# Value sums of two heads in one 32-row group of PSUM, in a two-layer decoder on one core

**Profiler page.** The page is one execution under the profiler, slowest core; times in us unless marked ns, Lnnn a source line. Parts: engine busy times, 40 slices in busy tenths (PEclk is TensorE's granted clock), DMA queues, the critical chain, the costliest instruction groups (busy, mean ns, idle before and its releaser), DMA issues.

```text
span 728.8 us, 14990 instructions
## 1 busy us (share of the span) xinstructions
PE 582.8 (80%) x4743; PEld 426.3 (58%) x4743; DVE 435.7 (60%) x1157; ACT 298.0 (41%) x679; POOL 239.4 (33%) x332
## 2 busy tenths in 40 slices
PE   3699996888988869898727998866999975675992
PEld 2344454566764649897515686643666753554991
DVE  4879886666765685456373465564555615577443
ACT  2585332255554315454203475631445451202660
POOL 6745513201010765253640113224000003271652
PEclk9889999999998999999768699995999995577997
DMA  9964988653400167532311000362553200013114
GB/s 285 308 131 131 285 239 229 151 128 89 121 5 1 40 212 240 160 93 69 76 27 35 1 1 1 100 157 76 137 124 84 69 2 0 0 49 97 34 35 133
DMA packets 87492, 75.71 MB, mean 104 GB/s; under 512 B 10456, under 2 KB 80752, under 8 KB 84512
## 3 DMA queue, kind: packets, MB, share of 16 engines
q1 hardware_dynamic: 82544, 66.80, 34.1%
q0 software_dynamic: 3296, 6.79, 3.2%
q10 hardware_dynamic: 1584, 1.26, 0.6%
HBM read 41.59 MB, written 32.98 MB: 102 GB/s over the span
## 4 chain that ended last, share of the span: by engine, by line
PE 50%; DVE 21%; issue 8%; DMA 6%; POOL 6%; ACT 5%; SPq 2%; DVEq 1%; POOLq 0%; ACTq 0%
PE ps L2326 5%; PE ps L1863 5%; PE ps L2196 4%; PE ps L2428 3%; PE ps L2161 3%; PE ps L2440 3%; PE ps L1827 3%; PE ps L2338 2%; PE ps L2180 2%; POOL xs_scr L839 2%; DMA f<-k_scr 2%; PE ps L2157 2%; ACT wa L1026 2%; PE ps L2014 2%; SPq L433 2%
## 5 line engine op out<-in xcount | busy, mean ns | idle before, releaser
L1445 DVE TENSOR_REDUCE negm<-ps 128x4 f32<-128x512 f32 x128 | 84.7, 688 | 55.7 <-PE ps L2161 53.3
L1026 ACT ACTIVATE wa<-ps 128x1024 f32<-128x1024 f32 x64 | 65.6, 1024 | 66.5 <-PE ps L2180 62.1
L2326 PE MATMUL ps<-nT,f 128*128 128x128 f32 x368 | 50.0, 280 | 3.8 <-DVE wb L1656 2.4
L2326 PEld LDWEIGHTS ps<-nT,f 128*128 128x128 f32 x368 | 45.6, 195 | 4.8 <-DVE wb L1656 3.0
L2196 PE MATMUL ps<-wa,f 128*32 128x128 f32 x1024 | 40.1, 283 | 5.0 <-ACTq L95 2.2
L710 POOL DMA_INDIRECT x_scr<-y_tok,selT x32 | 32.0, 1000 | 26.6 <-DVEq L1637 11.5
L1935 PE MATMUL ps<-identb 128*128 128x512 bf16 x100 | 34.1, 398 | 6.8 <-issue 2.7
L844 POOL DMA_INDIRECT y_scr<-f,stack x23 | 25.5, 1110 | 31.8 <-DVE f L1802 26.1
L2161 PE MATMUL ps<-stack 75*128 75x128 bf16 x352 | 35.5, 225 | 0.0
L2161 PEld LDWEIGHTS ps<-stack 75*128 75x128 bf16 x352 | 28.4, 101 | 12.2 <-issue 2.3
L1169 ACT ACTIVATE wa<-ps,rec 128x128 f32<-128x128 f32 x92 | 26.3, 368 | 17.6 <-PE ps L2428 17.5
(11 more groups left out here) (397 smaller groups left out, 1507.3 us busy)
## 6 DMA issues: line engine op xcount, KB each, us to landing
k_scr<-parts SPq DMA_DIRECT2D x48, 192.0 KB, 3.0
q_scr<-parts SPq DMA_DIRECT2D x48, 192.0 KB, 2.9
stack<-k_scr SPq DMA_DIRECT2D x11, 600.0 KB, 7.3
stack<-q_scr SPq DMA_DIRECT2D x11, 600.0 KB, 5.4
w_w<-in_w SPq DMA_DIRECT2D x2, 2048.0 KB
wb<-q_scr SPq DMA_DIRECT2D x5, 600.0 KB, 5.3
f<-k_scr SPq DMA_DIRECT2D x5, 600.0 KB, 7.1
x_scr<-sel SPq DMA_DIRECT2D x2, 1472.0 KB, 10.2
```

What stands on the lines that cost most here:

```text
L1026: link.release(act.activation(wa[:, u % 2, :], BF[u % 2], ACT.Exp, scale=SCALE), hWA.filled, hWA.at(stage, n * 4 + u), hB.freed)
L1445: v.tensor_reduce(negm[:, g4 * 4:g4 * 4 + 4, j], A[u % 2].rearrange("p (h k) -> p h k", h=4), AX.X, ALU.max, negate=True).then_inc(hA.free ...
L2326: last = mm(A[x % 2][:, c * S:(c + 1) * S], gu_of[x % NGU][:, c * S:(c + 1) * S], nT[:, k % 2, q * S:(q + 1) * S], start=True, stop=True)
```

**Timings so far.**

- median of 3 runs (range): 731.23 us (730.32 to 732.86)
- the profiled execution: its time, its span: 730.5 us, 728.8 us
- TensorE, VectorE, ScalarE, GpSimd busy: 582.8, 435.7, 298.0, 239.4 us
- mean granted TensorE clock: 0.898
- `ac0` (146.8 to 226 us), TensorE busy: 70.2 of 79.2 us
- four steps of `ac2` (535.4 to 581.6 us), TensorE busy: 44.8 of 46.2 us

**Computes.**

```
v = (values @ Wv.T).reshape(N, K, HEADS, HEAD_DIM)      # 16 heads of 8
k = (keys @ Wk.T).reshape(N, K, HEADS, HEAD_DIM)
q = (query @ Wq.T).reshape(N, Q, HEADS, HEAD_DIM)
att = jnp.einsum('nqhd,nkhd->nhqk', q, k)
att = jax.nn.softmax(att / np.sqrt(HEAD_DIM), axis=3)
out = jnp.einsum('nhqk,nkhd->nqhd', att, v).reshape(N, Q, EMBED)
return out @ Wo.T + bo
```

**Change tried.** Two heads now share a 32-row group. `v_batch` holds eight pairs of 32-column pieces per batch; in the first piece of a pair the head's nine columns stand in columns 0 to 8, in the second in columns 9 to 17, and all else is zero (the buffer is zeroed once per stage, L676, as it was). The second head's matmul adds to the first one's result. A batch then fills two pieces of 128 columns instead of four. `o_wide` moves to the first half of `w_wout`, a weight that is not read after the front, because `v_batch` now takes both rows of `f` that the two shared. VectorE reads the denominators and results by pair.

```diff
-        v_batch = [f[:, 4, j * 256:j * 256 + (H - 1) * VC + 32] for j in range(2)]
-        o_wide = f[:, 5, :]
+        v_batch = [f[:, 4 + j, :].rearrange("p (k s w) -> p k s w", k=H // 2, s=2) for j in range(2)]
+        o_wide = w["wout"][:, 0:2, :].rearrange("p c d -> p (c d)")
@@ copies (GpSimd)
-                    g.tensor_copy(v_batch[j][:, 0:H * VC],
-                                  vx[a][:, bass.ds(k, 1), :, :].rearrange("p o h c -> p (o h c)"))\
-                     .then_inc(hVB.filled, 1)
+                    pairs = vx[a][:, bass.ds(k, 1), :, :].rearrange("p o (k s) c -> p (o k) s c", s=2)
+                    g.tensor_copy(v_batch[j][:, :, 0, 0:VC], pairs[:, :, 0, :])
+                    g.tensor_copy(v_batch[j][:, :, 1, VC:2 * VC], pairs[:, :, 1, :]).then_inc(hVB.filled, 1)
@@ products_out (ScalarE)
-                    link.release(act.activation(o_wide, U, ACT.Copy), hOW.filled, hOW.at(stage, k), hU.freed)
+                    link.release(act.activation(o_wide, U[:, 0:2 * S], ACT.Copy), hOW.filled, hOW.at(stage, k), hU.freed)
@@ normalise_heads (VectorE)
-                    o = T.rearrange("p (h w) -> p h w", h=H)
-                    link(v.reciprocal(rec[:, :].unsqueeze(2), o[:, :, DH:VC]))
+                    o = T[:, 0:2 * S].rearrange("p (k w) -> p k w", k=H // 2)[:, :, 0:2 * VC].rearrange("p k (s c) -> p k s c", s=2)
+                    by_pair = rec[:, :].rearrange("p (k s) -> p k s", s=2).unsqueeze(3)
+                    link(v.reciprocal(by_pair, o[:, :, :, DH:VC]))
                     v.wait_ge(hO.freed, hO.at(stage, k))
-                    link.release(v.tensor_tensor(o_tok[:, j], o[:, :, 0:DH],
-                                                 rec[:, :].unsqueeze(2).broadcast_to([128, H, DH]), ALU.mult),
+                    link.release(v.tensor_tensor(o_tok[:, j].rearrange("p (k s) d -> p k s d", s=2), o[:, :, :, 0:DH],
+                                                 by_pair.broadcast_to([128, H // 2, 2, DH]), ALU.mult),
@@ values_sum (TensorE)
-                    for q in range(8):
-
-                        h = hh * 8 + q
-                        rows, cols = slice(h % 4 * 32, h % 4 * 32 + 32), slice(h // 4 * S, (h // 4 + 1) * S)
-                        last = mm(U[rows, cols], v_batch[j][:, h * VC:h * VC + 32], wa[:, u % 2, q * S:(q + 1) * S],
-                                  start=True, stop=True)
+                    for s in range(2):
+                        for k in range(4):
+
+                            q = 2 * k + s
+                            last = mm(U[k * 32:k * 32 + 32, hh * S:(hh + 1) * S], v_batch[j][:, hh * 4 + k, s, :],
+                                      wa[:, u % 2, q * S:(q + 1) * S], start=(s == 0), stop=(s == 1), skip_group_check=True)
@@ products_T (TensorE)
-                    transposes(stage, k, lambda c: o_wide[:, c * S:(c + 1) * S])
+                    pe.wait_ge(hT.freed, hT.at(stage, k))
+                    for c in range(2):
+                        last = tr(T[:, c * S:(c + 1) * S], o_wide[:, c * S:(c + 1) * S], ident[:, :])
+                    last.then_inc(hT.filled, 1)
```

**Forecast.** It took TensorE to bound `ac2`'s middle steps, while in `ac0` other engines end many waits. Savings of 4.0 us in `ac2` and 2.4 in `ac0` gave 6.4 off 731.23: 724.8 us, range 721.5 to 728.6 (8 in 10).

**After the run.** Faster: a run takes 0.6% less time than it did.

The changed kernel takes 725.7 us in the median (720.4 to 734.3, 20 runs), the kernel before 730.1 (724.3 to 734.9, 20 runs, taken beside it): a ratio of 0.994, 95% interval 0.991 to 0.997. The forecast was 724.8 in a range of 721.5 to 728.6. The gain is 4.5 us, 2.4 to 6.5 by the interval, where the sum had 6.4 off a median of 731.2. Ratios and their intervals leave out runs more than 1.5% above the fastest of their kernel and medians do not, so that a ratio can differ from the quotient of the medians.

The account below looks back on a forecast made before the run.

Parts of the forecast that it names:

- the sum: Whole kernel: 4.0 us in `ac2` plus 2.4 in `ac0`, 6.4 us off the median 731.23.
- the rival that only TensorE's own stretch pays: `ac0`'s savings all end in waits and only `ac2`'s 4.0 us remain: 727.2 us, chance 0.16.
- the copy at X1: Turns of `ac2`'s second half, waiting for ScalarE's copy out of `U`: the half copy saves 0.18 us a step there.
- `ac2`, 4.0: Second attention, mostly bound by TensorE: fewer turns and shorter copies, added up place by place, save 4.0 us.
- the savings ahead of the keys: Two early turn places of `ac2`, during the 7.52 us load of the next keys: they save nothing, TensorE then waits.
- X0.0: Turns in the first half of `ac2`'s first step, ahead of the load of the next keys: saves 0.22 us.
- `ac0`, 2.4 of at most 3.5: First attention: 1.3 us from six copies and 2.2 from nine turns; 2.4 taken, bounds 0 and 3.5.
- Two thirds: Share of `ac0`'s 3.5 us taken as gain, since one engine's saving ends where another's work is next: 2.4 us.
- The costs taken at nothing: GpSimd's doubled copies, VectorE's reads by pair and the second head's adding: each counted as 0 in the total.
- clock rivals: Half-clock stretches move: down, about 1.5 us lost, 726.3 us, chance 0.06; up, 722.0 us, chance 0.08.
- nothing in between takes the gain back: After each attention the chain goes on through work that starts when the attention ends, so the 6.4 us stay.
- X1.6: Turns near `ac2`'s end: could save 0.43 us, counted 0.20, as the pass behind soon waits for the stored maxima.

Follow-up runs that it names:

- e2: Changed kernel with two turns a batch, but the copy out of `U` 128x512 again: 724.74 us, ratio to the kernel before 0.992.
- e4: Changed kernel with six more turns a batch, eight in all, into columns nobody reads: 740.14 us, ratio to the kernel before 1.014.
- e3: Changed kernel with the 128x256 copy, but four turns a batch again, two into columns nobody reads: 725.58 us, ratio to the kernel before 0.995.
- e11: Kernel before (four turns, 128x512 copies) with one DMA storing both rows of maxima, nothing else changed: 726.67 us, ratio to the kernel before 0.995.
- e10: Changed kernel with one DMA storing both rows of maxima, timed a second time: 719.89 us, ratio to the kernel before 0.985.
- e0: The changed kernel once more, unchanged: 723.93 us, ratio to the kernel before 0.989.
- e9: The changed kernel a third time, unchanged: 725.58 us, ratio to the kernel before 0.9965.
- e1: Changed kernel with four turns a batch and the 128x512 copy again, keeping paired value sums, GpSimd copies and VectorE reads: 730.95 us, ratio to before 1.003.
- e5: Changed kernel with the first of GpSimd's two copies of a batch done four times: 722.92 us, ratio to the kernel before 0.989.
- e7: Changed kernel with the second head of a pair right behind the first in each value sum: 725.68 us, ratio to the kernel before 0.994.
- e6: Changed kernel with extra matmuls of unused result put into TensorE's pauses: 731.48 us, ratio to the kernel before 1.000.
- e8: Changed kernel with one DMA in place of two storing both rows of maxima: 720.85 us, ratio to the kernel before 0.989.

**Why the prediction was right.**

The mechanism is the forecast's: turns and copies that are gone come off TensorE's list and off the waits for ScalarE. That 725.7 lies so near 724.8 is in part luck: the kernel before, timed beside it, came out 1.1 us below the median that the sum started from, and the gain 1.9 us below the sum. By the gain alone, 4.5 us, the rival that only TensorE's own stretch pays (4.0) fits better than the forecast (6.4); it is the traces that decide against it, since `ac0` became shorter too.

**Turns and copies.** 0.22 a pair of turns: 0.40 a step for two pairs in `ac2` (e2), 0.10 a turn at the larger dose (e4). 0.18 for the copy at X1: 0.19 (e3). 0.62 a step was forecast, 0.57 to 0.61 came.

**`ac2`, 4.0.** That the savings ahead of the keys come to nothing was right: TensorE waits 1.61 us for them, where it waited 1.19, 0.4 longer where some 0.6 was expected (timelines of the changed kernel and of the kernel before).

```profile
523.34 0.39 PE L2158 MATMUL ps<-fullmask,identb 128*128 x1 [1.61 <-DMA f<-k_scr]
```

```profile
527.49 0.39 PE L2157 MATMUL ps<-fullmask,identb 128*128 x1 [1.19 <-DMA f<-k_scr]
```

Behind the keys the terms up to the start of the last copy add up to 3.4 of the 4.0 (the rest is X0.0, that copy and the last turn); where the store is in time, the tail is 3.5 us shorter (69.77 to 66.3).

**`ac0`, 2.4 of at most 3.5.** With the two batches ahead it is 2.5 us shorter from e11 to e10, where no wait for keys or stored maxima disturbs it. Between the two first profiles it is 2.9, and 4.1 from the kernel before to e0 or e9, but these hold the waits of the kernel before (0.97 and 0.53 us). Two thirds was a guess that the prediction didn't work out; it was a good one, and it held for the six extra turns of e4.

**The costs taken at nothing.** Value sums that add, GpSimd's pairs and VectorE's reads: e1, which has all three and none of the savings, is at 1.003 (0.999 to 1.006) with the kernel before's step to the hundredth; e5 and e7 take two of them further, and they stay small or hidden. That the two records of one fp32 matmul already add to the same words, as the prediction argues, no run shows; e7 answers the question without it.

**The clock, taken at nothing in the mean.** Both clock rivals were seen and neither is the result. Up: behind the pause at 223 to 225 us the clock stays up in the first profile, but in e0, e5 and e9 half-clock work shows there again. Down: in e6's profile, ahead of all that e6 adds, the pause ahead of `ac0`'s second keys grew to 1.38 us and half clock followed for 20 us, 8 us longer in all than the first profile where the prediction had reckoned 1.5. The same program gives 717 to 734 us with equal work. The largest piece of that lies behind the attentions: from the start of the last copy of `ac2` to the end it takes 125.5 to 127.5 us in five of the fourteen profiles and 130.6 to 131.7 in nine, and the changed kernel is in both groups (125.5, 131.0 and 126.1). Without e6 the lost clock there is 24 to 27 us in the first group and 30 to 33 in the second. What puts an execution into one or the other is not known.

**What the sum missed.** The sentence that nothing in between takes the gain back did not hold, and half-clock stretches that appear were on the prediction's own list of what would speak against it. For X1.6 it said that the pass behind it soon waits for the stored maxima and counted 0.20 of 0.43: in e9, where the store is in time, 0.18 came (2.98 us from M to B0 for 3.16). What it left out is a late store: with the cover used up, a store that lands late stands open, 1.25 and 1.78 us in two profiles, with half-clock work behind it, and the tail is then as long as before the change (69.78 and 70.17 for 69.77): the whole 3.5 us given back. In the five profiles with the changed kernel's turns, copies and two stores (the first, e0, e5, e7, e9) this happened twice, both times with a transfer of the instruction queue in the store's flight. That this is why the medians show 2.2 to 5.0 us rather than 6.4 is likely and not shown: 6.4 lies inside the interval of the first comparison, and how often the store is late over the runs that were only timed is not known. Nor is the single store's lead settled: it is some 5 us ahead of the changed kernel by the medians (12 runs), of which 0.1 us at the last B0 is seen to be its doing; the rest may be late stores that it escapes, fewer half-clock stretches or chance, since over the first 700 us e8's profile has the least lost clock (59.7 us) and e10's much (73.4).

**What to carry to other kernels.**

A saving on the engine that bounds a stretch is worth what its start-to-start pace in the timeline says, and where engines take turns, about two thirds of it. When work is taken out between a transfer's issue and its wait, look at how late that transfer lands at worst, not in the median, and at what else is transferred beside it, since the saving also takes away its cover. Compare single profiles by start-to-start times of equal work at full clock: their spans differ by more than the change is worth.

**What the runs showed of the hardware.**

The same program's executions take 717 to 734 us with equal work, and stretches at half clock move between its profiles. Stores of 8 KB land after 1.8 to 4.4 us in one run, 1.9 in the median; in eleven profiles all 70 that took more than 2.4 us had a 16 KB transfer of the queue that the profile calls "instruction" beside them, and in the two looked at packet by packet the last three packets start when it ends. An fp32 matmul that adds to words written by the one right before it costs some 0.025 us a call of eight, hardly anything. Fillers put in a pause behind which the clock is down run at half clock first (four in 1.87 us), and the kernel with 71 of them is 6 us longer.
